# Products of constants on TensorE around the changes of stage

**Profile.** How to read it: one execution, slowest core, us unless ns; L and a number is a source line. 1 busy time by engine, 2 the same in 40 slices (tenths; PEclk the granted TensorE clock), 3 DMA queues, 4 the chain that set the end, 5 groups by cost and what they waited for, 6 DMA issues and landing times. The chain is left out here.

```text
span 716.3 us, 12774 instructions
## 1 busy us (share of the span) xinstructions
PE 601.1 (84%) x3731; PEld 476.2 (66%) x3746; DVE 526.1 (73%) x1171; ACT 361.4 (50%) x862; POOL 370.1 (52%) x721
## 2 busy tenths in 40 slices
PE   1689988886689979985887888886799999999993
PEld 0456665564457767763665656664799999999972
DVE  2557779787377878866687778783998988777775
ACT  1256666463467757751366665653213444444442
POOL 2345777563254423447355667630814656666563
PEclk9999999899689989995599898896999999999998
DMA  3363333132000000002454223220000000000000
GB/s 92 72 185 71 77 65 71 41 64 41 0 1 0 1 0 2 1 0 70 111 157 125 60 59 65 60 53 16 0 1 2 9 8 2 8 8 2 8 9 15
DMA packets 47332, 29.20 MB, mean 41 GB/s; under 512 B 6288, under 2 KB 46240, under 8 KB 46752
## 3 DMA queue, kind: packets, MB, share of 16 engines
q1 hardware_dynamic: 47264, 28.39, 16.7%
HBM read 10.54 MB, written 1.05 MB: 16 GB/s over the span
## 5 line engine op out<-in xcount | busy, mean ns | idle before, releaser
L1381 DVE SCALAR_TENSOR_TENSOR qkv<-bank,ex,qkv 128x384 f32<-128x384 f32 x240 | 135.2, 612 | 26.5 <-PE bank L1062 24.9
L1354 POOL TENSOR_TENSOR x_res<-x_res,scaled 128x128 f32<-128x128 f32 x192 | 88.7, 462 | 66.1 <-ACT scaled L1465 51.6
L1465 ACT ACTIVATE scaled<-bank,w_over_den 128x128 f32<-128x128 f32 x224 | 63.2, 374 | 72.0 <-PE bank L1062 72.0
L1060 PE MATMUL bank<-proj_qkv_high,tT_high 128*128 128x384 f32 x256 | 90.2, 352 | 5.9 <-DVE qkv L1381 3.6
L475 DVE TENSOR_REDUCE negm<-bank 128x4 f32<-128x512 f32 x128 | 82.4, 682 | 13.8 <-PE bank L559 13.7
L412 ACT ACTIVATE pt<-bank 128x512 f32<-128x512 f32 x128 | 69.9, 599 | 36.4 <-PE bank L566 36.1
L1062 PE MATMUL bank<-proj_qkv_high,tT_low 128*128 128x384 f32 x256 | 87.3, 341 | 0.0
L1061 PE MATMUL bank<-proj_qkv_low,tT_high 128*128 128x384 f32 x256 | 86.9, 340 | 0.0
L1084 POOL TENSOR_TENSOR z_low<-hw,z_high 128x512 fp32r<-128x512 f32 x32 | 41.3, 1292 | 76.9 <-ACT z_high L1152 76.9
L566 PE MATMUL bank<-q2exp,kd 128*128 128x512 f32 x128 | 55.7, 487 | 17.1 <-ACT pt L412 10.0
L559 PE MATMUL bank<-kexp,q 128*128 128x512 f32 x128 | 66.3, 573 | 3.1 <-DMA kexp<-kd 2.2
(11 more groups left out here) (216 smaller groups left out, 1421.2 us busy)
## 6 DMA issues: line engine op xcount, KB each, us to landing
kexp<-kd SPq DMA_DIRECT2D x128, 64.0 KB, 2.0
q2exp<-q SPq DMA_DIRECT2D x128, 64.0 KB, 2.0
proj_qkv<-in_proj_qkv SPq DMA_DIRECT2D x4, 768.0 KB, 4.7
ctxc<-in_ctxT SPq DMA_DIRECT2D x32, 64.0 KB, 2.2
ew<-in_ew SPq DMA_DIRECT2D x2, 1024.0 KB
x_res<-in_x SPq DMA_DIRECT2D x1, 1024.0 KB, 4.8
proj_o<-in_proj_o SPq DMA_DIRECT2D x1, 1024.0 KB, 5.3
out_y<-x_res SPq DMA_DIRECT2D x8, 128.0 KB, 1.9
```

Of the source, the lines that this page charges most:

```text
L1060: pe.matmul(out, xh, wh, start=True, stop=False)
L1354: pool.tensor_tensor(into, start, part[:, c, :], ALU.add).then_inc(sidechain_r, 1)
L1381: dve.scalar_tensor_tensor(acc, bank, gate, acc, ALU.mult, ALU.add).then_inc(sum_r, 1)
L1465: mm = act.activation(k.scaled[n % 2][:, c, :], tile(out_bank(UNITS * p + u), c), ACT.Identity, scale=k.wo16[:, p % 2, t, e:e + 1])
```

**Timings so far.**

| | before |
|---|---|
| time, median of 3 | 716.13 us |
| the profiled execution: time / span | 717.97 / 716.3 us |
| mean granted TensorE clock | 0.921 |
| TensorE busy | 601.1 us (84%) |
| VectorE busy | 526.1 us (73%) |
| ScalarE busy | 361.4 us (50%) |
| GpSimd busy | 370.1 us (52%) |
| start of TensorE's work in feed-forward 0, attention 1, feed-forward 1 | 191.60, 324.70, 499.18 us |

**Reference program.**

```python
x = x + _L0_xattn_ref(_layernorm(x), ctx, ctx, ...)    # causal attention, 16 heads
x = x + _L0_ffn_ref(_layernorm(x), ...)                # 8 experts 128->256->128, top 2 of a router
x = x + _L1_xattn_ref(_layernorm(x), ctx, ctx, ...)    # attention with rotary positions and biases
x = x + _L1_ffn_ref(_layernorm(x), ...)
# the last one: w = softmax of gated similarity over 16 experts
#   q, k, v = sum_e w_e * (x @ p[e]);  o = attention(q, k, v) with one head
#   out = sum_e (w_e * o) @ o_proj[e]
```

**Modification.** A helper issues products of two bfloat16 constants, the identity and the mask (512 columns), into a bank. `count` of them are issued in these places: in attention 1 in step -1 ahead of five waits (10, 8, 3, 6, 8) and in step 0 ahead of the first pass (8); in both attentions in steps 16 and 17 ahead of the second pass (8), of the turning of the output (3) and of the next turning (3), after a wait for the last maxima, at the end (8), and in attention 0 once more after the last turning of router weights (8); in feed-forward 0 ahead of and after the last turning of its output (3, 8). The bank is one that has been read already or isn't written yet.

```diff
+def keep_clock(pe, k, bank, count):
+    for _ in range(count):
+        pe.matmul(bank[:], k.identb[:], k.mask_qk[:], start=True, stop=True)
...
+            def idle(b, before, after_last):
+                if b < 0 and n == 1 and before:
+                    keep_clock(pe, k, SC[0], before)
+                if b >= B and after_last:
+                    pe.wait_ge(max_r, QUADS * B)
+                    keep_clock(pe, k, SC[0], after_last)
...
                 if isin(p):
+                    idle(b, 10, 0)
                     pe.wait_ge(ctx_in[pp], 8 * (p - pp) + 16)
...
                     pe.matmul(IN[:, 0:256], k.ctxc[:, pp, :], k.wkv[n][:], start=True, stop=True).then_inc(kv_r, 1)
+                    idle(b, 8, 0)
                     pe.wait_ge(xn_r, p + 1)
...
                 if isin(b):
+                    if b == 0 and n == 1:
+                        keep_clock(pe, k, SC[0], 8)
                     pe.wait_ge(kexp_r[par], 32 * (b - par) + 64)
                     pe.wait_ge(q1_r, b + 1)
                     pass1((0, 1))
                 if isin(p):
+                    idle(b, 3, 0)
                     pe.wait_ge(kvc_r, p + 1)
...
                 if isin(t):
+                    if b > B:
+                        idle(b, 0, 3)
                     pe.wait_ge(pvc_r, t + 1)
...
                 if isin(p):
+                    idle(b, 6, 0)
                     pe.wait_ge(kpad_r, 2 * (p + 1))
...
                 if isin(s):
+                    idle(b, 0, 8)
                     pe.wait_ge(q2exp_r[pp], 32 * (s - pp) + 64)
                     pass2((0, 1))
                 if isin(t):
+                    if b > B:
+                        idle(b, 0, 3)
                     pe.wait_ge(on_r, t + 1)
...
                 if isin(p):
+                    idle(b, 8, 0)
                     pe.wait_ge(qpad_r, 2 * (p + 1))
...
             steps(pe, step)
+            idle(B, 0, 8)
             if n == 0:
                 route_pe(pe, r, 0, ROWS)
+                idle(B, 0, 8)
... feed-forward 0
             for u in range(G * N - LAG0, G * N):
                 down(u)
+            pe.wait_ge(silu_r, G * N)
+            keep_clock(pe, k, U[0], 3)
             turn_y(G - 1)
+            keep_clock(pe, k, U[0], 8)
```

**Effect.** Change in run time: -0.73%.

The kernel after takes 710.79 us, the median of 21 runs (706.62 to 715.32), against 716.26 us for the kernel before in its 21 runs. The ratio is 0.9927, with a 95% interval of 0.9909 to 0.9945: faster by 0.7%, 5.5 us. The two profiled executions lie further apart, 716.3 and 707.5 us of span. That pair is read here for where the time went, and the medians for how much. Every ratio leaves out runs more than 1.5% above the fastest of the same kernel, which matters for one kernel only: without the products at the barriers, two of its ten runs fall out, and the median of the other eight is 709.53 us, that of all ten 710.88.

A forecast was written before the change was run, and what follows sets the result against it. TensorE, at half speed, was taken to bound the changes of stage. Terms of about 12 us won, less 3 us at barriers and 2 us in attention 1's lead-in, left 7 us: 709 us, range 702 to 718.

The forecast's parts named there:

- Tail of attention 0: End of attention 0: its 32 small products take 1.1 instead of 1.94 us, the rest gains as much, together 2 us.
- start of feed-forward 0: First products of feed-forward 0: 5 us of products at half speed give 2.3 us at the held clock.
- Tail of attention 1 and barrier: End of attention 1: the tail gives 2 us, against a start 1 us later at the barrier behind it.
- Start of feed-forward 1: First five products of feed-forward 1, where VectorE then becomes the bound: 1.5 us won.
- Steps of attention 1, two steps shortened to 8.4 us: Start of attention 1: steps of 10.57 and 9.62 us become 8.4 us like later ones, 3.4 us won.
- Lead-in of attention 1: Before attention 1's steps: 1 us won by the clock, 2 us lost as groups of 8 outlast their waits.
- The three barriers: Eight products of 0.23 us right before each of three barriers start each stage 1 us later, 3 us lost.
- The way to the other side: At barriers and lead-in: the clock falls all the same, products of 0.43 us lie in the path, 723 us; slower 0.16.

**Why the prediction was right.**

The forecast was 709 us, from 12 us won by a held clock less 5 us of cost. Measured were 710.79 us, ratio 0.9927 (0.9909 to 0.9945), so the direction, the mechanism and nearly the size were right. That the sum came so close is in part luck: in the pair of traces the stretches that the forecast names gave 7.4 us, for 7 forecast, but the steps of attention 1 gave 2.7 us less than forecast, and its lead-in and feed-forward 1 gave 1.7 and 1.1 us more. The medians say 5.5 us.

**The main cause is TensorE's clock at the starts of the two feed-forward stages.** With the added products at the ends of the two attentions alone the kernel took 712.29 against 716.37 us (ratio 0.9944, 0.9912 to 0.9977), 4.1 of the 5.5 us; in its trace the start of feed-forward 0 was 2.6 us and feed-forward 1 2.5 us shorter than before, the tail of attention 1 with its barrier 1.6 us. With those around the start of attention 1 alone it took 715.78 us. With every added product in its place but 8 columns wide instead of 512, it took 718.28 against 716.37 us, and the granted clock fell again to 0.64 over the barrier to attention 1 and to 0.72 at the start of feed-forward 0, where it is 1.00 with 512 columns. That shows that it is the work of the products in the waits, not the instructions or their order. The Trainium skill says, in "TensorE: Matmul & The Clock Gate", Part 1, that half rate is the default state and that activity releases the throttle. These runs agree, as far as they go: over the barrier to attention 1 the clock was 0.64 with 8 columns and 1.00 with 512.

Term by term:

- *Tail of attention 0, forecast 2 us won, and start of feed-forward 0, 2.3 us, less 1 us at the barrier.* The sum of 3.3 us was measured as 2.49. The start gave 2.55 (10.25 to 7.70 us). The tail up to the last turning of router weights gave only 0.58 (9.84 to 9.26 us), so this term was sized too large. Its 32 small products did run at the full clock, but in three pieces with waits of 0.17 and 0.16 us for GpSimd's masking between them: from their first start to the end of the last it took 1.86 us (179.64 to 181.50), before the change 1.94 us. GpSimd's 2.4 us of masking set that pace. The barrier stretch grew by 0.64 us (3.13 to 3.77).
- *Tail of attention 1 and barrier, 1 us won net.* It was 1.43 us (11.48 to 10.05).
- *Start of feed-forward 1, forecast 1.5 us.* This was too small: 2.60 us in the pair of traces for the whole stage, and 3.8 us from its start to the last product for q, k and v (191.46 to 187.68 us). Every kernel whose last stage began at half speed took 191.4 to 191.5 us for that, and every one that began at the full clock 187.7 to 187.8 us. VectorE can take up one expert's result every 0.52 us (eight in 4.28 us); TensorE delivered one every 0.96 us at half speed and every 0.52 us at the full clock, so at half speed VectorE waited 0.34 us for each:

```profile
502.43 0.62 DVE L1381 SCALAR_TENSOR_TENSOR qkv<-bank,ex,qkv 128x384 f32<-128x384 f32 x1 [0.34 <-PE bank L1062]
503.39 0.62 DVE L1381 SCALAR_TENSOR_TENSOR qkv<-bank,ex,qkv 128x384 f32<-128x384 f32 x1 [0.34 <-PE bank L1062]
```

  In the first 30 us it was busy 26.4 us before the change and 28.0 after. For 150 us from then on TensorE is busy without a gap in both, so what was won at the start stays. Of the 3.8 us, 1.2 were lost again in the last 20 us, where nothing was changed: there the clock fell behind a wait of 1.86 us in the kernel after, and not behind the same wait, 1.85 us, in the kernel before.
- *Steps of attention 1, two steps shortened to 8.4 us, 3.4 us won.* This is where the reasoning failed. The forecast assumed that a clock held over the lead-in stays up in the steps behind it. The last added products of attention 1's start ended at about 331 us, and the clock fell again at about 335 us, behind the first of two waits, 1.30 and 1.77 us, that the change leaves empty: one step became 8.44 us (from 9.62), but the next stayed at 10.56 (from 10.57), and the one after took 9.20 (from 8.75). Of the three, 0.74 us was won. With these two waits filled as well, the clock was 1.00 throughout, the step of 10.56 us took 8.05, and the five steps took 42.79 us instead of 44.89. Single traces with these waits empty lie between 43.55 and 45.47 us, so the size of this gain is open, and the totals do not show it.
- *Lead-in of attention 1, 1 us won by the clock less 2 us for products longer than the waits.* It gained 0.68 us instead (8.96 to 8.28 us): at the full clock TensorE's own pieces became shorter (the projection of k and v 0.70 instead of 1.22 us, that of q 0.46 instead of 0.77, the two turnings 0.66 instead of 1.1 each), and the four groups between them added less than that. No run separates the two.
- *The three barriers, 1 us each.* Without the eight products in front of them, the stretch over the barrier was 1.1 us shorter at feed-forward 0 and that at feed-forward 1 1.0 us shorter; at attention 1, which started 0.53 us later with all products in, leaving them out saved nothing. There the ten products behind the barrier then ran in part at half speed. Between the traces before and after, the three barriers themselves grew by 0.5 to 0.6 us each. The size was about right or somewhat large, and the kernel without them took 709.53 us, ratio 0.9900 (0.9861 to 0.9939), not to be told from the change. At feed-forward 0 they give back more than they cost: without them the first products of feed-forward 0 started 0.43 us apart again and that stretch took 9.23 instead of 7.70 us. At the last barrier the clock held without them, so there they only cost.

The way to the other side, a clock that falls all the same with products of 0.43 us in the path, did occur in places: in the tail of attention 1 a part of one group of eight ran at half speed (3.06 us for the eight instead of 1.89). It did not decide the sum.

**What to carry to other kernels.**

Where TensorE waits at a change of stage and the profile shows its granted clock at half for many microseconds behind the wait, independent products in that wait can bring the clock back: here 512 columns each did it, and the same number with 8 columns each did not. Look at the whole row of waits up to where the pipeline is full, since behind two open waits of 1.3 and 1.8 us the clock was back at half here, and check for each group what it delays, at barriers above all. The gain was large where the next engine waited for TensorE's pace: at the start of feed-forward 1 it was 3.8 us. In the tail of attention 0, where GpSimd's masking took TensorE's place, it was 0.6 us.

**What the runs showed of the hardware that was not expected.**

The clock fell behind short waits. In the kernel after, a wait of 1.30 us at 334.2 us was followed by products at half speed, and in the kernel without products at the barriers so was the wait of 2.01 us at the barrier to feed-forward 0. Yet at the last barrier of that same kernel the clock held at 1.00, and a wait of 1.32 us in step 0 of its attention 1 was followed by products at full speed. The plainest pair lies near the end of feed-forward 1, where the code is the same: behind a wait of 1.86 us the clock was 0.63 over the next 3 us in the kernel after and 1.00 in the kernel with two more waits filled. Second product behind that wait, first in the one and then in the other:

```profile
690.86 0.63 PE L1089 MATMUL bank<-proj_o_low,o_high 128*128 128x512 f32 x1
...
691.56 0.39 PE L1093 MATMUL bank<-proj_o_low,o_high 128*128 128x512 f32 x1
```

From the start of feed-forward 1 to its last product for q, k and v these two agree within 0.2 us; in the rest the first is 1.2 us longer. The length of a single wait therefore does not tell whether the clock falls, and the same code of a stage can come out either way from one trace to the next. These runs do not show what decides it.

The mean granted clock of the profile is not to be trusted at the start of an execution. In the trace before, the clock is shown as 1.00 up to 40 us, while the projection of a sequence takes 1.22 us at 12.3 us and 1.16 us at 21.0 us, the durations that it has at 0.50 in attention 1 (1.22 and 1.16 us), and 0.65 us only from 43.2 us on. So the start of attention 0 probably ran at half speed as well. The change leaves it alone, and no run tries to fill it.
